# Gathered expert tokens in fifteen tiles of 512 and four of 256, with some low parts of weights moved to VectorE

## The chip, the cores and the metric

The kernel runs on one core of a Trainium2 chip. The metric is the device time of one execution in microseconds. Engines are named TensorE (PE in the profile, PEld for its weight loads), VectorE (DVE), ScalarE (ACT), GpSimd (POOL) and SyncE (SP). SBUF is the on-chip memory of 128 partitions, PSUM the banks that TensorE writes.

## The reference

One transformer layer on 4096 tokens (4 batches of 32 x 32) of 384 channels, in float32: an attention with relative position biases and 12 heads, and behind it a mixture of experts, which is what the change touches.

```python
x = x + conv_ref(_ln_c(x), Wq, bq, ...)          # attention
t = t + ffn_ref(_ln_t(t), shared_gate, ...)
# ffn_ref:
shared_out = _expert(x, shared_gate, shared_up, shared_down)   # silu(x@gw) * (x@uw) @ dw, 384 -> 768 -> 384
routing_probs = jax.nn.sigmoid(x @ router_w + routing_bias)    # 3 routed experts
scores, indices = jax.lax.top_k(routing_probs, 2)
scores = scores / scores.sum(axis=-1, keepdims=True)
...
combined = jnp.einsum('ebsh,bse->bsh', out_e, combine_w)
return shared_out + combined
```

Each token goes to two of three routed experts, so 8192 pairs of token and expert have to be worked out besides the shared expert's 4096.

## The kernel before

The function `attention` fills the first half of the time and `experts` the second. In `experts` the work is cut into blocks. Eight dense blocks (`DENSE`) of 512 tokens go through the shared expert; in them the router's logits, shares and counts are worked out too, and each pair of token and expert is written into a list of its expert in HBM (`slots`). Then come `FILLED` = 18 gathered tiles of 512 rows: 16 would hold the 8192 pairs, and two more are needed as each expert's list is filled up to whole tiles. `tile_map`, on VectorE, works out from the counts which rows of the lists (`list_at`) and which expert's weights (`weight_at`) each tile takes. Rows that no token fills point to a spare row.

Every matmul is done as three, on a high and a low part of each operand (`split_mm`), so all weights and activations are split: ScalarE writes the high part as a rounded copy (`high_part` for weights, `ws_hi`), and POOL subtracts it from the raw value (`low_part`, `ws_lo`, L1161). A block has `IT` = 6 steps. In a step TensorE makes the gate and up products of 128 inner columns for the 512 tokens (18 matmuls of 512 columns), then, in steps 0 and 1, transposes the next tile's tokens (L1517, six matmuls a step), then the down products of the step before (`down`, 12 matmuls of 384 columns, L1505 as all split matmuls). Between them ScalarE takes silu of the gate (L1280), VectorE multiplies with the up product (L1472), ScalarE copies the high part (L1287), VectorE subtracts for the low part (L1477), and only then may the down matmuls of that step run. In step 0 VectorE also takes the result of the block before from PSUM (`finish`, L1455, four pieces of 128 rows).

Each engine has its program written out in order and waits on semaphores. For a gathered tile `r` (block 8 + r):

- ScalarE makes the three high parts of the next tile's weights, pieces 0, 1, 2 (gate, up, down), at the end of steps 1, 2 and 3 (L1256). `ws_hi` and `ws_lo` hold two tiles; `raw`, into which the weights are fetched, holds one.
- POOL's program is, in this order, the token fetches of tile r + 2 (four indirect DMAs of 128 rows, L1186), then for each piece its low part and the fetch of the next weights into `raw` (L1166), and behind piece 0 the four indirect DMAs that add tile r - 1 to the output (`add_tile`, L1197). An indirect DMA is issued by POOL and takes its time there.
- TensorE waits for the low part of piece 0 and piece 1 before the gate and up matmuls of step 0, and for piece 2 before the first down matmuls of the block, which stand in step 1.

Before the first gathered tile POOL fetches all 18 lists, one DMA each (`fetch_list`, L1179). At the start of `experts`, POOL makes the shared weights' three low parts between the first `spread` (part of the normalisation of 512 tokens) and the second. The code of POOL's loop:

```python
for r in range(FILLED):
    if r + 2 < FILLED:
        fetch_tokens(r + 2)
    for m in range(PIECES):
        if r + 1 < FILLED:
            low_part(r + 2, m)
        if r + 2 < FILLED:
            fetch_weights(r + 2, m)
        if m == 0 and r:
            add_tile(r - 1)
add_tile(FILLED - 1)
```

Of the kernel before, what the change touches and what calls it, by code (L numbers as in the profile page):

```python
# [280 lines left out]
FILLED = 2 * DENSE + ROUTED - 1  # L281
# [674 lines left out]
def experts(nc, x_mid, bp, w_all, router_w, routing_bias, hn_rows, slots, out, bank):  # L956
    ctx = ExitStack()
    with ctx:
# [15 lines left out]
        above = sb("above", [P, P], BF16)  # L974
        all_ones = sb("all_ones", [P, P], BF16)
        RW = 4
        rw_raw = sb("rw_raw", [P, CK, RW])
# [27 lines left out]
        steps_i = sb("steps_i", [P, 8 + FILLED + FILLED + PIECES], I32)  # L1005
        steps_f = sb("steps_f", [P, 8 + FILLED + FILLED + PIECES])
        over = sb("over", [P, ROUTED, 8])
        tiles_of = sb("tiles_of", [P, ROUTED])
        until = sb("until", [P, 1])
        gap = sb("gap", [P, 2])  # L1010
# [8 lines left out]
        hundreds = steps_f[:, 0:8]  # L1019
        tile_no = steps_f[:, 8:8 + FILLED]  # L1020
        tile_row = steps_f[:, 8 + FILLED:8 + 2 * FILLED]
        piece_row = steps_f[:, 8 + 2 * FILLED:8 + 2 * FILLED + PIECES]
# [33 lines left out]
        ws_ready = sem("ws_ready")  # L1056
# [11 lines left out]
        T_AT = lambda B: (IT - 2, IT - 1) if B == DENSE else (0, 1)  # L1068
        route_at, count_at = [(0, 2), (1, 2), (1, 4)], [(0, 4), (1, 3), (1, 5)]
# [7 lines left out]
        tables = lambda: slots.rearrange("(r c) n -> r (c n)", c=QT)  # L1077

# [3 lines left out]
        def _(sp):  # L1082
# [39 lines left out]
            sp.wait_ge(y_out, FILLED * QT * 16)  # L1122
# [4 lines left out]
        def _(gp):  # L1127
# [10 lines left out]
            nc.gpsimd.iota(steps_i[:, 0:8], pattern=[[HALF, 8]], base=0, channel_multiplier=0)  # L1138
            nc.gpsimd.iota(steps_i[:, 8:8 + FILLED], pattern=[[1, FILLED]], base=0, channel_multiplier=0)
            nc.gpsimd.iota(steps_i[:, 8 + FILLED:8 + 2 * FILLED], pattern=[[P, FILLED]], base=0, channel_multiplier=1)  # L1140
            nc.gpsimd.iota(steps_i[:, 8 + 2 * FILLED:], pattern=[[P, PIECES]], base=PIECES * P, channel_multiplier=1)
# [17 lines left out]
            def low_part(n, m):  # L1159
                gp.wait_ge(ws_hid, n * PIECES + m + 1)  # L1160
                nc.gpsimd.tensor_tensor(ws_lo[:, n % 2, m, :], raw[:, m, :], ws_hi[:, n % 2, m, :].bitcast(F32),  # L1161
                                        ALU.subtract).then_inc(ws_ready, 1)

            def fetch_weights(r, m):
                gp.wait_ge(ws_ready, r * PIECES + m + 1)
                gp.indirect_dma_start(raw[:, m, :], None, w_all[:, :],  # L1166
                                      bass.IndirectOffsetOnAxis(ap=weight_at[:, r, m:m + 1], axis=0)).then_inc(raw_in[m], 16)
# [10 lines left out]
            def fetch_list(r):  # L1178
                gp.indirect_dma_start(listed[:, r].rearrange("p c n -> p (c n)"), None, tables(),  # L1179
                                      bass.IndirectOffsetOnAxis(ap=list_at[:, r:r + 1], axis=0)).then_inc(listed_in[min(r, 2)], 16)  # L1180

            def fetch_tokens(r):
                if r >= 2:
                    gp.wait_ge(t_full, (DENSE + r - 1) * QT)
                for c in range(QT):
                    gp.indirect_dma_start(ring[:, r % 2, c, :], None, hn_rows[:, :],  # L1186
                                          bass.IndirectOffsetOnAxis(ap=listed[:, r, c, 0:1], axis=0)).then_inc(y_in[r % 2], 16)

            def add_tile(r):
                gp.wait_ge(d_free, DENSE + r + 1)  # L1190
                if r == 0:
                    for n in range(RING):
                        gp.wait_ge(x_out[n], DENSE // RING * 16)
                else:
                    gp.wait_ge(y_out, r * QT * 16)
                for c in range(QT):
# [48 lines left out]
        def _(act):  # L1245
# [12 lines left out]
            def transposed(B, t):  # L1258
                act.wait_ge(t_full, B * QT + t + 1)
                nc.scalar.activation(hT_hi[:, B % 2, :, t * P:t * P + P],  # L1260
                                     columns(bank_of(B, t)[:, 0:C], CK), ACT.Copy).then_inc(t_hi, 1)
# [12 lines left out]
            for B in range(BLOCKS):  # L1274
                for i in range(IT):
# [4 lines left out]
                    nc.scalar.activation(gated[:, K % 2, :], g_ps[K % 2][:, :], ACT.Silu).then_inc(gated_done, 1)  # L1280
                    if B + 1 < BLOCKS and i in T_AT(B + 1):
                        for t in (2 * T_AT(B + 1).index(i), 2 * T_AT(B + 1).index(i) + 1):
                            transposed(B + 1, t)
# [3 lines left out]
                    nc.scalar.activation(hid_hi[:, K % 2, :], u_ps[K % 2][:, :], ACT.Copy).then_inc(hid_hid, 1)  # L1287
# [9 lines left out]
        def _(ve):  # L1297
# [31 lines left out]
            def transposed(B, t):  # L1329
                ve.wait_ge(t_hi, B * QT + t + 1)  # L1330
# [87 lines left out]
            def tile_map():  # L1418
                for e in range(ROUTED):
                    nc.vector.tensor_scalar(over[:, e, :], hundreds, taken[:, e:e + 1], float(-e * LIST), ALU.subtract, ALU.subtract)  # L1420
                ve.drain()
                nc.vector.tensor_scalar(over[:, :, :], over[:, :, :], 0.0, None, ALU.is_lt)
                ve.drain()
                nc.vector.tensor_reduce(tiles_of[:, :], over[:, :, :], AX.X, ALU.add)
                ve.drain()
                nc.vector.tensor_tensor(until[:, :], tiles_of[:, 0:1], tiles_of[:, 1:2], ALU.add)
                nc.vector.tensor_scalar(gap[:, :], tiles_of[:, 0:2], float(-P), float(LIST // QT), ALU.mult, ALU.add)
                ve.drain()
                nc.vector.tensor_scalar(beyond[:, 0, :], tile_no, tiles_of[:, 0:1], None, ALU.is_ge)
                nc.vector.tensor_scalar(beyond[:, 1, :], tile_no, until[:, 0:1], None, ALU.is_ge)  # L1430
                ve.drain()
                nc.vector.scalar_tensor_tensor(list_row[:, :], beyond[:, 0, :], gap[:, 0:1], tile_row, ALU.mult, ALU.add)
                nc.vector.tensor_tensor(later[:, :], beyond[:, 0, :], beyond[:, 1, :], ALU.add)
                ve.drain()
                nc.vector.scalar_tensor_tensor(list_row[:, :], beyond[:, 1, :], gap[:, 1:2], list_row[:, :], ALU.mult, ALU.add)
# [7 lines left out]
            def finish(B):  # L1443
# [4 lines left out]
                if r >= 2:  # L1448
                    ve.wait_ge(y_out, (r - 1) * QT * 16)
                for t in range(QT):  # L1450
# [11 lines left out]
            for t in range(QT):  # L1462
                transposed(0, t)
            add_bias(1)
            statistics(1)
            normalise(1)
            for B in range(BLOCKS):
                for i in range(IT):
# [3 lines left out]
                    nc.vector.tensor_tensor(u_ps[K % 2][:, :], u_ps[K % 2][:, :], gated[:, K % 2, :], ALU.mult).then_inc(hid_done, 1)  # L1472
                    if B + 1 < BLOCKS and i in T_AT(B + 1):
                        for t in (2 * T_AT(B + 1).index(i), 2 * T_AT(B + 1).index(i) + 1):
                            transposed(B + 1, t)
                    ve.wait_ge(hid_hid, K + 1)
                    nc.vector.tensor_tensor(hid_lo[:, K % 2, :], u_ps[K % 2][:, :], hid_hi[:, K % 2, :].bitcast(F32),  # L1477
# [9 lines left out]
                    if B + 2 < DENSE:  # L1487
# [11 lines left out]
        def _(pe):  # L1499
# [8 lines left out]
            def transpose(B, t):  # L1508
                ps = (g_ps, u_ps)[t % 2][(T_AT(B)[t // 2] + 1) % 2]
                r = B - DENSE  # L1510
                if r < 0:
                    pe.wait_ge(hn_ready, B * QT + t + 1)
                elif t == 0:
                    pe.wait_ge(y_in[r % 2], (r // 2 + 1) * QT * 16)
# [24 lines left out]
            def down(K):  # L1539
                B, i = divmod(K, IT)  # L1540
                c = max(B - DENSE + 1, 0) % 2
                if i == 0:
                    if B:
                        pe.wait_ge(d_free, B)
                    pe.wait_ge(ws_ready, max(B - DENSE + 1, 0) * PIECES + 3)
                pe.wait_ge(hid_ready, K + 1)
                w_hi, w_lo = columns(ws_hi[:, c, 2, :], IT), columns(ws_lo[:, c, 2, :], IT)
                for t in range(QT):
# [9 lines left out]
            for B in range(BLOCKS):  # L1558
                n = max(B - DENSE + 1, 0)
                c = n % 2  # L1560
                for i in range(IT):
                    K = B * IT + i
                    for m, ps, full in ((0, g_ps, g_full), (1, u_ps, u_full)):
                        if i == 0:
                            pe.wait_ge(ws_ready, n * PIECES + m + 1)
                            if m == 0:
                                pe.wait_ge(t_free, (B + 1) * QT)
                        if B + 1 < BLOCKS and i - 1 in T_AT(B + 1):
                            pe.wait_ge(t_free, (B + 1) * QT + 2 * T_AT(B + 1).index(i - 1) + m + 1)
# [7 lines left out]
                        elif K >= 2:  # L1577
# [3 lines left out]
                        split_mm(ps[K % 2][:, :], [(w_hi[:, q, cut], w_lo[:, q, cut], hT_hi[:, B % 2, q, :], hT_lo[:, B % 2, q, :])  # L1581
                                                   for q in range(CK)]).then_inc(full, 1)
                    if B + 1 < BLOCKS and i in T_AT(B + 1):
# [3 lines left out]
                        for t in (2 * T_AT(B + 1).index(i), 2 * T_AT(B + 1).index(i) + 1):  # L1587
# [57 lines left out]
```

## Time and profile before

| what | value |
|---|---|
| median of three runs | 2351.99 us (2350.94 to 2353.99) |
| the profiled execution | 2352.72 us |
| its span in the trace | 2350.9 us |
| mean granted TensorE clock | 0.964 |
| TensorE, POOL, VectorE, ScalarE busy | 94%, 66%, 54%, 43% |

Times in the trace are microseconds from the span's start. A row of the timeline gives start, length, engine, line, operation, output and inputs, and in brackets how long the engine was idle before and what ended that. The granted clock is a share of full speed: 1.00 is 2.4 GHz, 0.50 is 1.2 GHz. Matmuls overlap one another, so what one costs in a stream is read from the distance between starts, not from its length.

### The profile page before, as it was taken

What the parts mean: (1) busy time and instruction counts of PE and PEld (TensorE: products, weight loads), DVE (VectorE), ACT (ScalarE), POOL (GpSimd) and SP (SyncE); (2) the same over time, 40 slices, a digit from 0 to 9 for tenths busy, and PEclk for the clock granted to TensorE, in tenths of its full rate; (3) what the DMA queues carried; (4) which work ended last, traced back from release to release, by engine and by line L of the source; (5) the groups of instructions that cost most, each with busy time, mean ns of one, the idle gap of its engine ahead of it and who ended that gap; (6) DMA issues with size and microseconds to landing.
All of it is one profiled execution on the core that took longest, in us unless ns stands there. A gap on an engine that the chain in (4) does not pass through costs nothing. (4 is left out here: it accounts for less than half of the span.)

```text
span 2350.9 us, 31432 instructions
## 1 busy us (share of the span) xinstructions
PE 2203.5 (94%) x11224; PEld 1630.4 (69%) x11224; DVE 1271.5 (54%) x2215; ACT 1002.3 (43%) x1617; POOL 1543.8 (66%) x1115
## 2 busy tenths in 40 slices
PE   4799999999999999999964999999999999999997
PEld 3456556655666555666533888888788888888886
DVE  5567777778777777777724555543233323332322
ACT  2255555555555555555432222223334343434331
POOL 3288777887788778878873122116876777777672
PEclk8699999999999999999985999999999999999999
DMA  7444443653446434454105122114354444444432
GB/s 223 99 118 119 119 104 92 169 134 98 110 120 159 122 92 123 121 144 110 41 7 200 41 42 63 46 28 170 118 143 123 146 119 144 121 141 121 141 88 27
DMA packets 254795, 261.54 MB, mean 111 GB/s; under 512 B 121264, under 2 KB 213168, under 8 KB 247344
## 3 DMA queue, kind: packets, MB, share of 16 engines
q1 hardware_dynamic: 228496, 167.17, 26.7%
q0 software_dynamic: 25376, 92.17, 13.9%
q8 instruction: 90, 1.47, 0.3%
q14 instruction: 65, 0.53, 0.1%
q10 hardware_dynamic: 768, 0.20, 0.0%
HBM read 169.43 MB, written 89.84 MB: 110 GB/s over the span
## 5 line engine op out<-in xcount | busy, mean ns | idle before, releaser
L603 POOL TENSOR_TENSOR psum_acc<-psum_acc,PT 128x512 f32<-128x512 f32 x576 | 731.2, 1302 | 42.3 <-ACT PT L666 41.3
L666 ACT ACTIVATE PT<-bank 128x512 f32<-128x512 f32 x768 | 453.5, 599 | 485.5 <-PE bank L925 471.1
L785 DVE TENSOR_REDUCE nm<-bank 128x1 f32<-128x512 f32 x768 | 518.6, 686 | 197.9 <-PE bank L901 191.9
L1472 DVE TENSOR_TENSOR bank<-bank,gated 128x512 f32<-128x512 f32 x156 | 109.2, 700 | 565.8 <-PE bank L1505 565.6
L1505 PE MATMUL bank<-hT_hi,ws_hi 128*128 128x512 f32 x936 | 370.8, 396 | 22.5 <-POOL ws_lo L1161 17.5
L1161 POOL TENSOR_TENSOR ws_lo<-raw,ws_hi 128x2304 fp32r<-128x2304 f32 x57 | 304.0, 5346 | 121.9 <-ACT ws_hi L1256 121.6
L1505 PE MATMUL bank<-hT_lo,ws_hi 128*128 128x512 f32 x936 | 371.6, 397 | 0.0
L1505 PE MATMUL bank<-hT_hi,ws_lo 128*128 128x512 f32 x936 | 371.4, 397 | 0.0
L901 PE MATMUL bank<-K,Q 128*128 128x512 f32 x768 | 332.1, 441 | 12.5 <-DVE nm L785 8.5
L924 PE MATMUL bank<-Q,K 128*128 128x512 f32 x768 | 318.2, 414 | 2.5 <-ACT PT L666 2.4
L925 PE MATMUL bank<-Q,K 128*128 128x512 f32 x768 | 302.8, 394 | 0.0
L901 PEld LDWEIGHTS bank<-K,Q 128*128 128x128 f32 x768 | 147.2, 192 | 204.1 <-DVE nm L785 161.1
L1280 ACT ACTIVATE gated<-bank 128x512 f32<-128x512 f32 x156 | 93.3, 598 | 366.5 <-PE bank L1505 366.5
L603 POOL TENSOR_TENSOR psum_acc<-PT 128x512 f32<-128x512 f32 x96 | 125.4, 1315 | 188.2 <-ACT PT L666 186.6
L1505 PEld LDWEIGHTS bank<-hT_hi,ws_hi 128*128 128x128 f32 x936 | 179.0, 191 | 61.5 <-POOL ws_lo L1161 19.8
L1505 PE MATMUL bank<-ws_hi,hid_hi 128*128 128x384 f32 x624 | 217.8, 349 | 0.0
L1505 PE MATMUL bank<-ws_hi,hid_lo 128*128 128x384 f32 x624 | 213.2, 342 | 0.0
L1505 PE MATMUL bank<-ws_lo,hid_hi 128*128 128x384 f32 x624 | 212.2, 340 | 0.0
L1505 PEld LDWEIGHTS bank<-hT_hi,ws_lo 128*128 128x128 f32 x936 | 178.6, 191 | 38.3
L937 PE MATMUL bank<-PT,V 128*32 128x512 f32 x1536 | 204.6, 605 | 0.2 <-ACT PT L666 0.2
L1505 PEld LDWEIGHTS bank<-hT_lo,ws_hi 128*128 128x128 f32 x936 | 178.6, 191 | 34.2
L924 PEld LDWEIGHTS bank<-Q,K 128*128 128x128 f32 x768 | 145.1, 189 | 69.9 <-ACT PT L666 47.1
(181 smaller groups left out, 3071.6 us busy)
## 6 DMA issues: line engine op xcount, KB each, us to landing
g_rows<-g_flat SPq DMA_DIRECT2D x192, 128.0 KB, 3.9
Q<-q_rows SPq DMA_DIRECT2D x72, 256.0 KB, 3.8
K<-k_rows SPq DMA_DIRECT2D x72, 256.0 KB, 5.2
k_rows<-staging SPq DMA_DIRECT2D x24, 512.0 KB, 3.2
q_rows<-staging SPq DMA_DIRECT2D x24, 512.0 KB, 3.1
g_skewed<-g_rows SPq DMA_DIRECT2D x192, 64.0 KB, 2.4
out<-ring SPq DMA_DIRECT2D x9, 768.0 KB, 3.8
w_hi<-w_split SPq DMA_DIRECT2D x33, 192.0 KB, 3.3
```

Source lines behind the costliest of these rows:

```text
L603: nc.gpsimd.tensor_tensor(psum_acc[:, j, :], slot(s[1] - 1) if kt == 1 else psum_acc[:, j, :], slot(s[1]), ALU.add).then_inc(sum_done, 1)
L666: nc.scalar.activation(PT[:, n % PT_BUFS, :], st_ps[n % ST_BANKS][:, :], ACT.Exp).then_inc(exp_done, 1)
L785: nc.vector.tensor_reduce(nm[:, i % 2, i // 2:i // 2 + 1], mx_ps[i % 2][:, :], AX.X, ALU.max, negate=True).then_inc(mx_done, 1)
L901: mm(mx_ps[i % 2][:, :], Q[:, h, A, j, t * P:t * P + P], K[:, gi % 2, j, A, keys], start=True, stop=True).then_inc(mx_full, 1)
L924: mm(ps[:, :], K[:, gi % 2, j, A, keys], Q[:, h, A, j, :], start=True, stop=False)
L925: mm(ps[:, :], K[:, gi % 2, j, B, keys], Q[:, h, B, j, :], start=False, stop=True).then_inc(s_full, 1)
L937: last = mm(pv_ps[j * D:j * D + D, :], V[:, gi % 2, kt, j * D:j * D + D], PT[:, (HG * s[1] + j) % PT_BUFS, :], start=kt == 0, stop=kt == K ...
L1161: nc.gpsimd.tensor_tensor(ws_lo[:, n % 2, m, :], raw[:, m, :], ws_hi[:, n % 2, m, :].bitcast(F32), ALU.subtract).then_inc(ws_ready, 1)
L1280: nc.scalar.activation(gated[:, K % 2, :], g_ps[K % 2][:, :], ACT.Silu).then_inc(gated_done, 1)
L1472: nc.vector.tensor_tensor(u_ps[K % 2][:, :], u_ps[K % 2][:, :], gated[:, K % 2, :], ALU.mult).then_inc(hid_done, 1)
L1505: last = mm(out, a, c, start=first and n == 0, stop=final and n == len(ops) - 1)
```

## The change

The gathered tiles become `FULL` = 15 of 512 rows and `SHORT` = 4 of 256, 19 in all and 8704 rows in place of 9216. `parts(B)` says how many pieces of 128 rows a block has, 4 or 2, and every loop over pieces, every width and every semaphore count in tokens follows it. A short tile has the same six steps, with 256 columns in its gate and up matmuls and half as many down matmuls, transposes, evacuations, token fetches and additions; its weights are the same three pieces. `tile_map` gets longer, as it deals out the full tiles first and lists what is left in short ones; there is one list more to fetch.

`by_vector` names the low parts that VectorE makes instead of POOL: piece 0 of the shared weights, whole and behind the first transposes; and piece 0 of the last three short tiles, in two halves at the end of steps 1 and 2 of the short blocks before them. In those blocks POOL takes the pieces in the order 1, 0, 2, so the output additions come between the low parts of pieces 1 and 2. The semaphore `ws_ready` becomes one for each piece.

```diff
-FILLED = 2 * DENSE + ROUTED - 1
+FULL, SHORT = 2 * DENSE - 1, ROUTED + 1
+FILLED = FULL + SHORT
...
+        parts = lambda B: QT if B < DENSE + FULL else QT // 2
+        upto = lambda B: sum(parts(b) for b in range(B))
+        gathered = lambda r: (upto(DENSE + r) - upto(DENSE)) * 16
+        fetched = lambda r: sum(parts(DENSE + q) for q in range(r % 2, r + 1, 2)) * 16
+        by_vector = [(0, 0)] + [(n, 0) for n in range(FULL + 2, FILLED + 1)]
...
-        ws_ready = sem("ws_ready")
+        ws_ready = [sem(f"ws_ready{m}") for m in range(PIECES)]
...
+        turned = lambda B, i: [t for t in (2 * T_AT(B).index(i), 2 * T_AT(B).index(i) + 1) if t < parts(B)]
...
             spread(0)
-            for m in range(PIECES):
+            for m in range(1, PIECES):
                 low_part(0, m)
...
-                for m in range(PIECES):
-                    if r + 1 < FILLED:
+                for m in range(PIECES) if (r + 2, 0) not in by_vector else (1, 0, 2):
+                    if r + 1 < FILLED and (r + 2, m) not in by_vector:
                         low_part(r + 2, m)
...
+            def low_part(n, m, part, of):
+                cols = slice(part * PIECE // of, (part + 1) * PIECE // of)
+                ve.wait_ge(ws_hid, n * PIECES + m + 1)
+                op = nc.vector.tensor_tensor(ws_lo[:, n % 2, m, cols], raw[:, m, cols], ws_hi[:, n % 2, m, cols].bitcast(F32), ALU.subtract)
+                if part == of - 1:
+                    op.then_inc(ws_ready[m], 1)
...
             for t in range(QT):
                 transposed(0, t)
+            low_part(0, 0, 0, 1)
             add_bias(1)
...
+                    if i in (1, 2) and B > DENSE and (B - DENSE + 2, 0) in by_vector:
+                        low_part(B - DENSE + 2, 0, i - 1, 2)
...
-                for t in range(QT):
+                for t in range(parts(B)):
                     cols = slice(t * P, t * P + P)
...
-                        split_mm(ps[K % 2][:, :], [(w_hi[:, q, cut], w_lo[:, q, cut], hT_hi[:, B % 2, q, :], hT_lo[:, B % 2, q, :])
-                                                   for q in range(CK)]).then_inc(full, 1)
+                        cols = slice(0, parts(B) * P)
+                        split_mm(ps[K % 2][:, cols], [(w_hi[:, q, cut], w_lo[:, q, cut], hT_hi[:, B % 2, q, cols], hT_lo[:, B % 2, q, cols])
+                                                      for q in range(CK)]).then_inc(full, 1)
```

In `tile_map` 15 VectorE operations on eight levels, each closed by a drain, become 30 on thirteen.

## Rows read from the trace of the kernel before

**Rows 1.** The page, busy time: us (share of the span) and instructions of each engine.

```profile
PE 2203.5 (94%) x11224; PEld 1630.4 (69%) x11224; DVE 1271.5 (54%) x2215; ACT 1002.3 (43%) x1617; POOL 1543.8 (66%) x1115
```

**Rows 2.** The chain that ended last, from one block's first transposes: start us, us, what.

```profile
2184.40 0.66 PE bank L1517 x6
...
2223.06 0.66 PE bank L1517 x6
```

**Rows 3.** Timeline of TensorE through one step of a full block.

```profile
1850.04 0.33 PE L1505 MATMUL bank<-ws_hi,hid_hi 128*128 128x384 f32 x1
...
1852.15 0.39 PE L1505 MATMUL bank<-hT_hi,ws_hi 128*128 128x512 f32 x1
...
1856.27 0.33 PE L1505 MATMUL bank<-ws_hi,hid_hi 128*128 128x384 f32 x1
```

**Rows 4.** Timeline of TensorE: 256 columns on half the rows, and the router.

```profile
209.46 0.98 PE L875 MATMUL bank<-rel_g,staging 64*128 64x256 f32 x12
210.37 0.50 PE L924 MATMUL bank<-Q,K 128*128 128x512 f32 x1
...
1562.25 0.25 PE L1527 MATMUL bank<-rw,hT_hi 128*128 128x8 f32 x1
1562.36 0.25 PE L1528 MATMUL bank<-rw,hT_lo 128*128 128x8 f32 x1
```

**Rows 5.** Timeline of POOL in block 22.

```profile
2195.10 5.17 POOL L1161 TENSOR_TENSOR ws_lo<-raw,ws_hi 128x2304 fp32r<-128x2304 f32 x1 [6.71 <-ACT ws_hi L1256]
...
2201.80 1.61 POOL L1197 DMA_INDIRECT out<-ring,listed  x1 [0.31 <-issue]
...
2208.46 5.76 POOL L1161 TENSOR_TENSOR ws_lo<-raw,ws_hi 128x2304 fp32r<-128x2304 f32 x1
...
2215.52 5.17 POOL L1161 TENSOR_TENSOR ws_lo<-raw,ws_hi 128x2304 fp32r<-128x2304 f32 x1
```

**Rows 6.** Groups of VectorE and ScalarE, 1700 to 2340: xcount | busy us, mean ns.

```profile
L1472 DVE TENSOR_TENSOR bank<-bank,gated 128x512 f32<-128x512 f32 x99 | 69.3, 700 | 380.7 <-PE bank L1505 380.7
...
L1256 ACT ACTIVATE ws_hi<-raw 128x2304 fp32r<-128x2304 f32 x46 | 97.9, 2128 | 0.0
L1287 ACT ACTIVATE hid_hi<-bank 128x512 fp32r<-128x512 f32 x99 | 59.4, 600 | 150.1 <-DVE bank L1472 150.1
```

**Rows 7.** The tile raw, 1700 to 2300: its fetches.

```profile
DMA to landing us min/median/max: 5.7/5.9/7.6
```

**Rows 8.** POOL and TensorE ahead of full pace; then busy by engine, PEclk, DMA.

```profile
1658.99 0.94 POOL L1179 DMA_INDIRECT listed<-slots,list_at  x1 [0.31 <-issue]
...
1677.95 0.80 PE L1505 MATMUL bank<-hT_hi,ws_hi 128*128 128x512 f32 x1 [3.96 <-POOL ws_lo L1161]
...
1677.90:1681.30 3.40, 3.35 (x8) 2.67 (x9) 0.00 (x0) 0.00 (x0) 3.11 (x2) 0.50 0.37 108
```

**Rows 9.** Timeline of VectorE and POOL at the start of the experts.

```profile
1264.11 5.42 DVE L1307 TENSOR_TENSOR ring<-ring,bp_b 128x384 f32<-128x384 f32 x1
...
1263.86 15.66 POOL L1161 TENSOR_TENSOR ws_lo<-raw,ws_hi 128x2304 fp32r<-128x2304 f32 x3 [6.07 <-ACT ws_hi L1256]
...
1280.81 1.65 DVE L1323 TENSOR_SCALAR hn<-ring,mv,rstd 128x384 f32<-128x384 f32 x4 [9.02 <-POOL rstd L1157]
```

**Rows 10.** Timeline of VectorE and POOL at the end.

```profile
2336.06 2.19 DVE L1455 TENSOR_SCALAR ring<-bank,listed 128x384 f32<-128x384 f32 x4 [2.47 <-PE bank L1505]
2338.53 1.55 POOL L1197 DMA_INDIRECT out<-ring,listed  x1 [26.40 <-DVE ring L1455]
2340.39 1.56 POOL L1197 DMA_INDIRECT out<-ring,listed  x1 [0.30 <-issue]
```

**Rows 11.** Timeline of VectorE and TensorE around the tile map.

```profile
1583.22 0.50 DVE L1420 TENSOR_SCALAR over<-steps_f,taken 128x8 f32<-128x8 f32 x3
...
1587.86 0.69 DVE L1477 TENSOR_TENSOR hid_lo<-bank,hid_hi 128x512 fp32r<-128x512 f32 x1 [0.67 <-ACT hid_hi L1287]
...
1591.92 0.33 PE L1505 MATMUL bank<-ws_hi,hid_hi 128*128 128x384 f32 x1
```

More of the change, by code:

```diff
@@ L1004, in experts @@
         empty = sb("empty", [P, QT, 2], I32)
[L1005 to L1010, printed above, removed]
+        steps_i = sb("steps_i", [P, 2 * CHUNKS + 2 * FILLED + PIECES], I32)
+        steps_f = sb("steps_f", [P, 2 * CHUNKS + 2 * FILLED + PIECES])
+        over = sb("over", [P, ROUTED, 2, CHUNKS])
+        pieces_of = sb("pieces_of", [P, ROUTED])
+        pairs_of = sb("pairs_of", [P, ROUTED])
+        until = sb("until", [P, 3])
+        short_of = sb("short_of", [P, 2])
+        gap = sb("gap", [P, 4])
+        tmp = sb("gap_parts", [P, 4])
         beyond = sb("beyond", [P, 2, FILLED])
@@ L1121, in _ @@
             store_sum(DENSE - 1)
-            sp.wait_ge(y_out, FILLED * QT * 16)
+            sp.wait_ge(y_out, gathered(FILLED))
             for n in range(RING):
@@ L1178, in fetch_list @@
             def fetch_list(r):
-                gp.indirect_dma_start(listed[:, r].rearrange("p c n -> p (c n)"), None, tables(),
+                n = parts(DENSE + r)
+                gp.indirect_dma_start(listed[:, r, 0:n].rearrange("p c n -> p (c n)"), None, tables() if n == QT else short_tables(),
                                       bass.IndirectOffsetOnAxis(ap=list_at[:, r:r + 1], axis=0)).then_inc(listed_in[min(r, 2)], 16)
@@ L1183, in fetch_tokens @@
                 if r >= 2:
-                    gp.wait_ge(t_full, (DENSE + r - 1) * QT)
-                for c in range(QT):
+                    gp.wait_ge(t_full, upto(DENSE + r - 1))
+                for c in range(parts(DENSE + r)):
                     gp.indirect_dma_start(ring[:, r % 2, c, :], None, hn_rows[:, :],
@@ L1194, in add_tile @@
                 else:
-                    gp.wait_ge(y_out, r * QT * 16)
-                for c in range(QT):
+                    gp.wait_ge(y_out, gathered(r))
+                for c in range(parts(DENSE + r)):
                     gp.indirect_dma_start(out[:, :], bass.IndirectOffsetOnAxis(ap=listed[:, r, c, 0:1], axis=0),
@@ L1279, in _ @@
                         act.wait_ge(hid_done, K - 1)
-                    nc.scalar.activation(gated[:, K % 2, :], g_ps[K % 2][:, :], ACT.Silu).then_inc(gated_done, 1)
+                    n = parts(B) * P
+                    nc.scalar.activation(gated[:, K % 2, 0:n], g_ps[K % 2][:, 0:n], ACT.Silu).then_inc(gated_done, 1)
                     if B + 1 < BLOCKS and i in T_AT(B + 1):
-                        for t in (2 * T_AT(B + 1).index(i), 2 * T_AT(B + 1).index(i) + 1):
+                        for t in turned(B + 1, i):
                             transposed(B + 1, t)
@@ L1419, in tile_map @@
                 for e in range(ROUTED):
-                    nc.vector.tensor_scalar(over[:, e, :], hundreds, taken[:, e:e + 1], float(-e * LIST), ALU.subtract, ALU.subtract)
+                    nc.vector.tensor_scalar(over[:, e].rearrange("p a n -> p (a n)"), hundreds, taken[:, e:e + 1], float(-e * LIST),
+                                            ALU.subtract, ALU.subtract)
                 ve.drain()
-                nc.vector.tensor_scalar(over[:, :, :], over[:, :, :], 0.0, None, ALU.is_lt)
+                nc.vector.tensor_scalar(over[:, :, :, :], over[:, :, :, :], 0.0, None, ALU.is_lt)
@@ new lines, in tile_map @@
+                nc.vector.tensor_scalar(pairs_of[:, 2:3], until[:, 0:1], -1.0, float(FULL), ALU.mult, ALU.add)
+                ve.drain()
+                nc.vector.scalar_tensor_tensor(short_of[:, :], pairs_of[:, 0:2], -2.0, pieces_of[:, 0:2], ALU.mult, ALU.add)
+                nc.vector.tensor_tensor(tmp[:, 0:2], pairs_of[:, 1:3], pairs_of[:, 0:2], ALU.subtract)
+                nc.vector.tensor_scalar(gap[:, 0:2], pairs_of[:, 0:2], float(-P), float(LIST // QT), ALU.mult, ALU.add)
+                ve.drain()
@@ new lines, in tile_map @@
+                nc.vector.tensor_tensor(until[:, 1:2], short_of[:, 0:1], short_of[:, 1:2], ALU.add)
+                nc.vector.scalar_tensor_tensor(tmp[:, 2:4], tmp[:, 0:2], 2.0, short_of[:, :], ALU.mult, ALU.subtract)
+                nc.vector.tensor_scalar(beyond[:, 0, 0:FULL], tile_no[:, 0:FULL], pairs_of[:, 0:1], None, ALU.is_ge)
+                nc.vector.tensor_scalar(beyond[:, 1, 0:FULL], tile_no[:, 0:FULL], until[:, 0:1], None, ALU.is_ge)
+                nc.vector.tensor_scalar(beyond[:, 0, FULL:], tile_no[:, FULL:], short_of[:, 0:1], None, ALU.is_ge)
@@ new lines, in tile_map @@
+                ve.drain()
+                nc.vector.tensor_scalar(beyond[:, 1, FULL:], tile_no[:, FULL:], until[:, 1:2], None, ALU.is_ge)
+                nc.vector.tensor_scalar(gap[:, 2:4], tmp[:, 2:4], float(P), float(2 * LIST // QT), ALU.mult, ALU.add)
+                nc.vector.tensor_scalar(until[:, 2:3], pairs_of[:, 0:1], float(2 * P), None, ALU.mult)
+                ve.drain()
+                nc.vector.tensor_scalar(list_row[:, FULL:], tile_row[:, FULL:], until[:, 2:3], None, ALU.add)
@@ L1436, in tile_map @@
+                nc.vector.scalar_tensor_tensor(list_row[:, 0:FULL], beyond[:, 1, 0:FULL], gap[:, 1:2], list_row[:, 0:FULL], ALU.mult, ALU.add)
+                ve.drain()
+                nc.vector.scalar_tensor_tensor(list_row[:, FULL:], beyond[:, 1, FULL:], gap[:, 3:4], list_row[:, FULL:], ALU.mult, ALU.add)
                 nc.vector.tensor_scalar(later[:, :], later[:, :], float(PIECES * P), None, ALU.mult)
@@ L1448, in finish @@
                 if r >= 2:
-                    ve.wait_ge(y_out, (r - 1) * QT * 16)
-                for t in range(QT):
+                    ve.wait_ge(y_out, gathered(r - 1))
+                for t in range(parts(B)):
                     if r < 0:
@@ L1544, in down @@
                         pe.wait_ge(d_free, B)
-                    pe.wait_ge(ws_ready, max(B - DENSE + 1, 0) * PIECES + 3)
+                    pe.wait_ge(ws_ready[2], max(B - DENSE + 1, 0) + 1)
                 pe.wait_ge(hid_ready, K + 1)
                 w_hi, w_lo = columns(ws_hi[:, c, 2, :], IT), columns(ws_lo[:, c, 2, :], IT)
-                for t in range(QT):
+                for t in range(parts(B)):
                     cols = slice(t * P, t * P + P)
@@ L1586, in _ @@
                             pe.wait_ge(hid_ready, K)
-                        for t in (2 * T_AT(B + 1).index(i), 2 * T_AT(B + 1).index(i) + 1):
+                        for t in turned(B + 1, i):
                             transpose(B + 1, t)
```

68 lines of the change are left out of this document (38 added, 30 removed).

## The prediction

> **What bounds the kernel now.** I read the page first: TensorE is busy 94% of the span, POOL 66%, VectorE 54% [rows 1], but those are means over an attention half and an expert half. The chain that ended last is then the view to read: through the gathered tiles it is nothing but matmuls and transposes, and a block (one tile) repeats every 2223.06 - 2184.40 = 38.66 us without a wait [rows 2]. So full blocks are bound by TensorE, and fewer columns there are worth time, as long as no other engine takes over. Which one would is read from POOL's timeline inside a block [rows 5] and from the durations of ScalarE and VectorE [rows 6].
>
> One step of a block is 18 matmuls of 512 columns, 1852.15 to 1856.27, 4.12 us (0.229 each), and 12 of 384 columns, 1850.04 to 1852.15, 2.11 us (0.176 each) [rows 3]. Block number 22 (gathered tile 14, the last full one after the change) begins one such half step before the transposes at 2184.40, at 2180.28. I count time from there. The last block's result is taken from PSUM from 2336.06 [rows 10], at 155.8, and the span ends at 170.6.
>
> **A short tile on TensorE.** The trace has no 128-row matmul of 256 columns. From below: the router's 8-column matmuls, each with its own 128x128 weights, start 0.11 us apart, so the weight load alone costs that. From above: twelve matmuls of 256 columns, in pairs on half the rows, take 0.91 us from their first start to the next matmul, 0.152 a pair [rows 4]. Between: the line through 0.229 and 0.176 gives 0.123 at 256 columns. I take 0.12, on the line and nearer the weight load. A short step is then 18 x 0.12 + 6 x 0.176 = 2.16 + 1.05 = 3.21 us instead of 6.23, and a short block 6 x 3.21 + 0.66 for six transposes = 19.9 instead of 38.66. With TensorE alone, four short tiles in place of three full ones would put the last result at 120.2 instead of 155.8: block 22 loses one group of transposes (38.0), the first short block still holds a full tile's last 12 matmuls and waits about 0.4 for four evacuations (21.4), two of 19.9, and a last one of 21.0 with the drain of its final step.
>
> **POOL in a short tile.** A tile brings three weight pieces whatever its length. In a full block POOL's chain is [rows 5]: low part 0 from 2195.10 for 5.17, a weight fetch, four additions to the output from 2201.80, low part 1 until 2214.22 (12.42 us from the first addition), low part 2 until 2220.69. It starts 14.8 into the block and is 1.7 late of the block's end, 9 us before anyone needs it. In a short block it cannot hide. The change gives piece 0 to VectorE in blocks 23 to 25 and orders the rest: low part 1, fetch 1, fetch 0, additions, low part 2, fetch 2. Low part 1 can't start before ScalarE's high part 1 in step 2, and the down matmuls of the next block's step 1 need low part 2.
>
> In numbers, block 23 starts at 38.0. Step 0 takes 2.16 + 0.66 + 2.11, so step 1's gate and up end at 45.1. VectorE is then done with four evacuations (45.4) and multiplies, ScalarE copies (46.25) and makes high part 0 (2.12 us by rows 6, to 48.4). VectorE's first half of the low part follows. No row has this shape. In proportion to the 0.70 of 512 columns [rows 6], 1152 columns cost 1.58, without the fixed share some 1.2; I take 1.4, so it ends at 49.8, and step 2's multiply, due at 48.7, waits 1.1 behind it. Copy, high part 1: 52.8. (256-column steps on these engines I take at 0.43 and 0.40, between half of 0.70 and 0.60 and the whole.) POOL's low part 1 runs 52.9 to 58.1. Two fetches follow (one takes 1.53 from low part to addition, a second 1.25, as a list fetch with the idle time before it [rows 8]), then four additions of full tile 14 and low part 2, 12.42: 73.3. TensorE reaches the down matmuls that need it at 59.4 + 2.16 + 0.66 + 1.05 + 2.16 = 65.4. It stands still for 7.9 us.
>
> From 73.3 the loop is closed by POOL: down matmuls and the next gate and up (3.2), the clock (below, 1.7), multiply, copy and high part 1 (3.3 with the hand-overs), low part 1 (5.2), two fetches (2.8), two additions and low part 2 (12.42 - 2 x 1.86 = 8.7): 98.2. The third time round there are no fetches left: 120.5. From there TensorE has one down group, four steps, the wait for the last low part of the hidden values (0.7) and the last group: 1.05 + 12.84 + 0.7 + 1.05, so 136.1. That is 19.7 less than 155.8; POOL takes back 16 of the 35.6.
>
> The clock: after a wait of 3.96 us the granted clock was 0.50 for 3.4 us, eight matmuls where sixteen fit [rows 8], that is the 1.2 GHz level and 1.7 lost. I charge that twice, after the stalls of about 8 and 3 us.
>
> Fetched weights land after 5.9 us, at most 7.6 [rows 7]; high part 0 of the next tile is due 6 us or more after its fetch everywhere above, so I charge nothing; each microsecond beyond would stall ScalarE and all behind it.
>
> **VectorE's halves and POOL's port.** At 1264.11 one VectorE addition of two SBUF operands took 5.42 us, just while POOL's low part ran from 1263.86 [rows 9]: the later one stood for the whole of the earlier. The new halves have two SBUF operands too. Half 2 starts right after step 2's hidden low part, 1.6 us before POOL's low part 1 may begin, so it goes first. Half 1 of blocks 24 and 25 meets POOL's low part 2 and stands, but at that moment TensorE waits for the same low part. I charge nothing on the path.
> The Trainium skill, SBUF — State Buffer, section Who interferes with whom, has this as a rule: a VectorE instruction with two SBUF inputs and a GpSimd instruction that reads SBUF block each other for a whole instruction, issue order deciding. The 5.42 agrees. By that rule alone, six halves standing 5.2 us each on the path would cost 31 us.
>
> **The rest.** End: two multiplies fewer of four (2.19 in all) and two additions fewer at 1.86 [rows 10]: -4.8. One more list fetch at 1.25, on a POOL chain that TensorE waits for (3.96 at 1677.95) [rows 8]: +1.25. The longer tile map: thirteen levels of small VectorE operations instead of eight, about 5 x 0.26 + 10 x 0.1 = 2.3 us. It ends in a hidden low part that was done at 1588.55 and is needed at 1591.92 [rows 11]: 3.4 us of cover, so nothing; without cover it would cost the 2.3. The first low part: VectorE makes it from about 1263.9 to 1266.5, POOL then needs 2 x 5.2 instead of 3 x 5.2. But the second transposes wait for statistics that come after four two-operand additions on VectorE, which ran before POOL's first low part and now queue behind it; one stood 5.4 already [rows 9]. If POOL wins each turn, they end after its second low part, and the normalised rows at 1280.81 come 1.5 later; if VectorE keeps its turn, 0.7 earlier. I take +1.5, as POOL won over the fourth addition in that row.
>
> **Sum.** -19.7 - 4.8 + 1.25 + 1.5 = -21.7. Against the profiled execution's 2352.72 (span 2350.9) that is 2331.0; it stands 0.7 above the median of the runs, so I forecast 2330 (2322 to 2338 for this case, from 0.112 to 0.152 per matmul and halves of 1.2 to 1.6).
>
> **Rivals.**
> POOL does not bind, chance 0.12: if additions or low parts overlap more than in a full block, TensorE's own 120.2 holds: -35.6 - 4.8 + 2.75, so 2314. Against it, the order in which POOL issues is fixed and its 5.2 and 1.86 hardly vary in the rows.
> VectorE's halves collide with POOL on the path, chance 0.11: if half 2 falls behind POOL's low part, VectorE stands up to 5.2 us with the next step's multiply queued behind it, and ScalarE and TensorE follow. One or two such hits give 2335 to 2341. From the fifth hit on (21.7 / 5.2 = 4.2) it is slower; all six give 2330 + 31 = 2361. For it speaks the 5.42; against it, the order of the two in a step. I give 0.02 to the slower end. This is the case that the skill's port rule, SBUF — State Buffer, would make.
> Width does not pay, chance 0.04: if a 256-column matmul costs 0.229, short steps take 5.17, TensorE binds, the last result comes at 166.9 and the time is 2352 + 11.1 - 4.8 + 2.75 = 2361. Rows 4 speak against it.
> The number of columns is fixed when the kernel is built, so that the tiles are not shorter at all is no case.
>
> **How the numbers follow.** Forecast 0.73, the rivals 0.12, 0.11 and 0.04. The range 2316 to 2344 leaves out most of the 2314 case and the slow ends, and takes in single collisions and a weight landing that is late once per block. A measurement here tells about 0.2% (5 us) from no change: faster 0.91, same 0.03, slower 0.06.
>
> **What would show it.** Matmuls of 256 columns starting 0.12 apart. TensorE waiting for POOL's low part once in each of the last three blocks, about 8, 3 and 1.4 us. Granted clock 0.5 after the first. Short blocks of about 21, 30, 25 and 22 us. Additions at the end: two. Full blocks at 38.66 still. The forecast falls if the waits in short blocks are for something else (weights landing, VectorE's halves), or if the 0.12 is not met.

## The result and the profile after

The changed kernel took 2330.2 us (median of four runs, 2327.52 to 2334.74) against 2352.19 us: a ratio of 0.9908, 95% interval 0.989 to 0.9926. Beside later experiments it was timed again at 2331.05 (ratio 0.9909, 0.9896 to 0.9923). The forecast was 2330, in 2316 to 2344. The profiled execution took 2328.66, with a span of 2326.9, 24.0 less than before.

The page after: busy time of each engine, then the granted clock in the 40 slices. TensorE lost 36.5 us of busy time, POOL 11.3 [rows 1].

```profile
PE 2167.0 (93%) x11248; PEld 1608.1 (69%) x11248; DVE 1284.2 (55%) x2241; ACT 1002.7 (43%) x1628; POOL 1532.5 (66%) x1113
...
PEclk8699999999999999999995999999999999999999
```

The chain that ended last in the kernel after. Block 22's transposes stand at 2185.41, 1.0 later than in [rows 2]; the next blocks' at 2221.43 and 2242.72. Full blocks still repeat every 38.65 us (2146.59 to 2185.24 in TensorE's timeline). Up to 2246.63 the chain is TensorE, but for 2.2 us from 2224.21 in which it goes through VectorE's evacuations (left out below). Then come 7.22 us in which TensorE stood, and from 2260 on it runs through ScalarE and POOL.

```profile
2185.41 0.66 PE bank L1568 x6
2186.06 35.37 PE bank L1556 x180
2221.43 0.66 PE bank L1568 x6
...
2246.63 7.22 issue
2253.85 5.73 PE bank L1556 x24
2260.35 2.13 ACT ws_hi L1274
2262.55 5.18 POOL ws_lo L1178
```

TensorE's timeline in blocks 23 and 24. The 18 matmuls of 256 columns start from 2224.03 to 2226.06, 0.119 apart, where 512 columns took 0.229 [rows 3]. The wait is in front of the down matmuls of block 24's step 1; the view doesn't name its releaser, but POOL's row that ends just before does.

```profile
2224.03 0.28 PE L1556 MATMUL bank<-hT_hi,ws_hi 128*128 128x256 f32 x1
2224.15 0.28 PE L1556 MATMUL bank<-hT_lo,ws_hi 128*128 128x256 f32 x1
...
2226.06 0.28 PE L1556 MATMUL bank<-hT_hi,ws_lo 128*128 128x256 f32 x1
...
2253.85 0.66 PE L1556 MATMUL bank<-ws_hi,hid_hi 128*128 128x384 f32 x1 [7.22 <-issue]
```

POOL's timeline in blocks 23 and 24, and at the end (before: [rows 5], [rows 10]). Low part 1 from 2233.49, additions from 2241.45, low part 2 from 2248.12 to 2253.75: TensorE goes on 0.1 us later. The end has two additions.

```profile
2233.49 5.17 POOL L1178 TENSOR_TENSOR ws_lo<-raw,ws_hi 128x2304 fp32r<-128x2304 f32 x1 [8.39 <-ACT ws_hi L1274]
...
2241.45 1.62 POOL L1215 DMA_INDIRECT out<-ring,listed  x1 [0.30 <-issue]
...
2248.12 5.63 POOL L1178 TENSOR_TENSOR ws_lo<-raw,ws_hi 128x2304 fp32r<-128x2304 f32 x1
2254.02 1.82 POOL L1183 DMA_INDIRECT raw<-in_experts,weight_at  x1 [0.27 <-POOL ws_lo L1178]
...
2318.50 1.56 POOL L1215 DMA_INDIRECT out<-ring,listed  x1 [13.70 <-DVE ring L1502]
2320.36 1.55 POOL L1215 DMA_INDIRECT out<-ring,listed  x1 [0.31 <-issue]
```

VectorE's timeline at the start of the experts (before: [rows 9]), in block 24 and at the end. The bias additions (L1326) now take 11.75 us in all. In block 24 the first half of the low part stands 3.95 us beside POOL's low part 2, the second takes 1.35.

```profile
1265.49 2.56 DVE L1356 TENSOR_TENSOR ws_lo<-raw,ws_hi 128x2304 fp32r<-128x2304 f32 x1 [1.45 <-ACT ws_hi L1274]
1267.96 11.75 DVE L1326 TENSOR_TENSOR ring<-ring,bp_b 128x384 f32<-128x384 f32 x4
...
2251.02 3.95 DVE L1356 TENSOR_TENSOR ws_lo<-raw,ws_hi 128x1152 fp32r<-128x1152 f32 x1 [3.04 <-ACT ws_hi L1274]
...
2260.83 1.35 DVE L1356 TENSOR_TENSOR ws_lo<-raw,ws_hi 128x1152 fp32r<-128x1152 f32 x1
...
2317.08 1.14 DVE L1502 TENSOR_SCALAR ring<-bank,listed 128x384 f32<-128x384 f32 x2 [1.41 <-PE bank L1556]
```

The four short blocks: busy by engine, then granted clock, DMA share and GB/s. They take 21.1, 29.7, 24.9 and 22.0 us; the second and third also have less than full clock.

```profile
2219.30:2240.40 21.10, 20.96 (x156) 20.76 (x156) 10.33 (x19) 11.08 (x17) 11.25 (x7) 1.00 0.25 95
2240.40:2270.10 29.70, 22.48 (x152) 22.19 (x152) 12.38 (x19) 11.32 (x18) 22.88 (x12) 0.83 0.57 163
2270.10:2295.00 24.90, 21.89 (x154) 21.60 (x153) 9.99 (x19) 11.31 (x17) 16.78 (x8) 0.93 0.50 156
2295.00:2317.00 22.00, 20.54 (x149) 19.77 (x147) 6.35 (x15) 4.61 (x12) 9.32 (x4) 1.00 0.28 35
```

### The profile page after: what moved, and what is told of

Read it like the earlier page. It is cut to its first block and busy times, and to the rows that moved or that the text cites. A ratio compares the mean times of both kernels' runs of the same rounds, so it can differ in the third digit from the quotient of the medians.

```text
span 2326.9 us, 31540 instructions
## 1 busy us (share of the span) xinstructions
PE 2167.0 (93%) x11248; PEld 1608.1 (69%) x11248; DVE 1284.2 (55%) x2241; ACT 1002.7 (43%) x1628; POOL 1532.5 (66%) x1113
## 5 line engine op out<-in xcount | busy, mean ns | idle before, releaser
L1521 DVE TENSOR_TENSOR bank<-bank,gated 128x512 f32<-128x512 f32 (+1 forms) x162 | 106.9, 660 | 531.8 <-PE bank L1556 525.1
L1556 PE MATMUL bank<-hT_hi,ws_hi 128*128 128x512 f32 (+1 forms) x972 | 369.6, 380 | 19.2 <-POOL ws_lo L1178 9.5
L1556 PE MATMUL bank<-hT_lo,ws_hi 128*128 128x512 f32 (+1 forms) x972 | 369.7, 380 | 0.0
L1556 PE MATMUL bank<-hT_hi,ws_lo 128*128 128x512 f32 (+1 forms) x972 | 369.3, 380 | 0.0
L1299 ACT ACTIVATE gated<-bank 128x512 f32<-128x512 f32 (+1 forms) x162 | 91.7, 566 | 350.7 <-PE bank L1556 350.7
L1556 PEld LDWEIGHTS bank<-hT_hi,ws_hi 128*128 128x128 f32 x972 | 186.5, 192 | 54.4 <-POOL ws_lo L1178 11.4
L1556 PE MATMUL bank<-ws_hi,hid_hi 128*128 128x384 f32 x600 | 210.3, 350 | 11.8 <-issue 11.3
L1556 PEld LDWEIGHTS bank<-hT_lo,ws_hi 128*128 128x128 f32 x972 | 186.4, 192 | 30.1
L1556 PE MATMUL bank<-ws_hi,hid_lo 128*128 128x384 f32 x600 | 205.4, 342 | 0.0
L1556 PE MATMUL bank<-ws_lo,hid_hi 128*128 128x384 f32 x600 | 204.4, 341 | 0.0
```

The costliest lines, as they stand in the source:

```text
L1299: nc.scalar.activation(gated[:, K % 2, 0:n], g_ps[K % 2][:, 0:n], ACT.Silu).then_inc(gated_done, 1)
L1521: nc.vector.tensor_tensor(u_ps[K % 2][:, 0:n], u_ps[K % 2][:, 0:n], gated[:, K % 2, 0:n], ALU.mult).then_inc(hid_done, 1)
L1556: last = mm(out, a, c, start=first and n == 0, stop=final and n == len(ops) - 1)
```

## Experiments

Each ratio is to the kernel before as it was timed beside that run. Theory A is the prediction's: in short blocks the loop through POOL sets the pace, by what stands between a tile's high parts and its last low part. The rivals: VectorE's halves or late weights cause the waits; VectorE's relief of POOL is what makes short tiles pay. The stage that tells them apart is read in each trace from the first transpose of block 22 to the start of the last evacuation ("stage"), since the time before it varies from one execution to the next: in seven traces whose code is the same up to block 22 its first transpose starts between 2185.24 and 2189.82.

| kernel | time, us | ratio to before (95%) | stage, us |
|---|---|---|---|
| before | 2352.19 | 1 | 151.8 |
| the change | 2330.2 | 0.9908 (0.989 to 0.9926) | 131.8 |
| the change, timed again | 2331.05 | 0.9909 (0.9896 to 0.9923) | 132.3 |
| pool_all | 2333.82 | 0.9919 (0.9906 to 0.9933) | 134.4 |
| adds_last | 2320.67 | 0.9863 (0.9848 to 0.9878) | 120.7 |
| two_pieces | 2320.26 | 0.9864 (0.9849 to 0.9879) | 119.8 |
| two_apart | 2313.04 | 0.9835 (0.9822 to 0.9849) | 116.1 |
| late_halves | 2332.71 | 0.9915 (0.99 to 0.993) | 132.3 |
| pool_start | 2330.14 (one run) | | 131.9 |
| bias_first | 2327.35 | 0.9896 (0.9881 to 0.9911) | 132.1 |
| best | 2301.75 | 0.9779 (0.9766 to 0.9792) | 116.2 |
| best_apart | 2295.07 | 0.976 (0.9747 to 0.9773) | 116.1 |

**pool_all: POOL makes every low part of the short tiles.**

```diff
-        by_vector = [(0, 0)] + [(n, 0) for n in range(FULL + 2, FILLED + 1)]
+        by_vector = [(0, 0)]
```

> Takes VectorE's halves out of the short blocks: POOL makes all three low parts there, in the order 0, additions, 1, 2. Theory A (in a short block the loop through POOL and TensorE sets the pace, and what counts is how much POOL does between a tile's high parts and its last low part): worked out with the changed kernel's own durations, the pieces come earlier by one step (piece 0 can start after step 1, not step 2) and POOL does 5.2 us more per tile, so TensorE waits about 7 us for piece 1 and 1.5 for piece 2 in the second short block, then about 2 and 1.4, then 0.6 and 1.2; the end moves by less than 3 us, so 2330 within 3. Theory B (POOL's relief by VectorE is what makes short tiles pay): each of three blocks gets 5.2 us longer, 2345.

The stage got 2.6 us longer and the time about 3, where theory B wanted 15. TensorE waits for piece 1 instead of piece 2, 6.75 and 3.47 us, as this view of its timeline shows, and 2.06 the third time; the waits of 1.2 to 1.5 for piece 2 did not come. The edit also takes the order back to 0, 1, 2, so the run weighs halves and order together. POOL's first low part of a short block starts 44.1 us after block 22's first transpose here and 48.3 in the change, as in the order 1, 0, 2 it waits for a later high part: that takes back most of the 5.2 us that VectorE's halves save it.

```profile
2250.03 0.58 PE L1556 MATMUL bank<-hT_hi,ws_hi 128*128 128x256 f32 x1 [6.75 <-POOL ws_lo L1178]
2275.99 0.58 PE L1556 MATMUL bank<-hT_hi,ws_hi 128*128 128x256 f32 x1 [3.47 <-POOL ws_lo L1178]
```

**adds_last: the output additions behind low part 2 in short blocks.**

```diff
-                    if m == 0 and r:
+                    if r and m == (0 if (r + 2, 0) not in by_vector else 2):
                         add_tile(r - 1)
```

> In the short blocks the output additions are issued behind low part 2 instead of between low parts 1 and 2; nothing else changes. Theory A (additions stand in the way of low part 2): the first wait of 7.5 us in the second short block goes to under 1, the next are about 1 and 3, none in the last; about 11 us less, 2319. Rival (the waits come from weights landing late or from VectorE's halves standing behind POOL): no change, 2330.

The stage fell by 11.1 us, as worked out, and the time by 10. The wait of 7.2 us is gone; what is left are these two on TensorE (expected 1 and 3). In POOL's rows low part 2 follows the fetches at once. So the additions were what held low part 2 back, and the wait was for neither weights nor VectorE.

```profile
2267.88 0.39 PE L1556 MATMUL bank<-hT_hi,ws_hi 128*128 128x256 f32 x1 [1.59 <-POOL ws_lo L1178]
...
2275.54 0.41 PE L1556 MATMUL bank<-ws_hi,hid_hi 128*128 128x384 f32 x1 [2.40 <-issue]
```

```profile
2238.07 5.18 POOL L1178 TENSOR_TENSOR ws_lo<-raw,ws_hi 128x2304 fp32r<-128x2304 f32 x1 [8.39 <-ACT ws_hi L1274]
...
2245.75 5.16 POOL L1178 TENSOR_TENSOR ws_lo<-raw,ws_hi 128x2304 fp32r<-128x2304 f32 x1
...
2252.44 1.62 POOL L1215 DMA_INDIRECT out<-ring,listed  x1 [0.30 <-issue]
```

**two_pieces: VectorE makes pieces 0 and 1, POOL adds first and makes piece 2.**

```diff
+        by_vector = [(0, 0)] + [(n, m) for n in range(FULL + 2, FILLED + 1) for m in (0, 1)]
...
+                short = (r + 2, 0) in by_vector
+                if short:
+                    add_tile(r - 1)
...
+                    if i in (1, 2, 3, 4) and B > DENSE and (B - DENSE + 2, 0) in by_vector:
+                        low_part(B - DENSE + 2, (i - 1) // 2, (i - 1) % 2, 2)
```

> In the short blocks VectorE makes pieces 0 and 1 in halves of steps 1 to 4 and POOL issues the additions first and makes piece 2 alone. Theory A: nothing that TensorE needs is late but a wait of some 2 us at the last block, where VectorE's half in step 4 meets POOL's low part 2 at the port; short blocks of about 20 us, 14 us less than the changed kernel, 2316. Rival (the twelve halves stand behind POOL's low parts or VectorE becomes the bound): no gain or a loss, 2330 or more.

The stage fell by 12 us and the time by 10, 4 short of the number. The one wait left is the one foretold: VectorE's half stands 4.86 us beside POOL's low part from 2279.22, and TensorE waits 1.80 for it. The four executions spread from 2316.92 to 2323.43.

```profile
2280.72 4.86 DVE L1359 TENSOR_TENSOR ws_lo<-raw,ws_hi 128x1152 fp32r<-128x1152 f32 x1
...
2279.22 5.15 POOL L1178 TENSOR_TENSOR ws_lo<-raw,ws_hi 128x2304 fp32r<-128x2304 f32 x1 [4.68 <-ACT ws_hi L1277]
...
2285.64 0.39 PE L1559 MATMUL bank<-hT_hi,ws_hi 128*128 128x256 f32 x1 [1.80 <-DVE ws_lo L1359]
```

**two_apart: as two_pieces, with POOL waiting for VectorE's last half.**

```diff
+                    if short and m == 2:
+                        gp.wait_ge(ws_ready[1], r + 3)
```

> As the kernel in which VectorE makes pieces 0 and 1 of the short tiles, but POOL waits for VectorE's last half before its low part 2 in the last round too, where the half stood 4.86 us behind it. Theory A with the port (the later of the two stands for the whole of the earlier, and here it is on the path): the half takes 1.4, TensorE's wait of 2.1 us and the half clock behind it go, from block 22's transposes to the last evacuation 116 instead of 119.8, and the time 3 to 4 us less, 2317. Rival (that wait has another cause): 119.8 stays.

The stage is 116.1, as expected, and no wait of TensorE over 0.35 us is left in it: what the prediction worked out for TensorE alone (120.2 from the block's start, 4.1 of them ahead of the transposes). The time fell by 7 rather than 3 to 4; in the two profiled executions 3.7 of 5.9 are the stage and 2.1 lie ahead of block 22, where both run the same code. A half beside POOL cost on this path what it made TensorE wait (1.80), and the half clock behind it: in two_pieces the granted clock was 0.5 from about 2286.75 to 2290.2, 3.4 us, of which half is lost.

```profile
2278.72 1.35 DVE L1361 TENSOR_TENSOR ws_lo<-raw,ws_hi 128x1152 fp32r<-128x1152 f32 x1
...
2280.15 5.17 POOL L1178 TENSOR_TENSOR ws_lo<-raw,ws_hi 128x2304 fp32r<-128x2304 f32 x1 [7.74 <-DVE ws_lo L1361]
```

**late_halves: the change with VectorE's halves in steps 2 and 3.**

```diff
-                    if i in (1, 2) and B > DENSE and (B - DENSE + 2, 0) in by_vector:
-                        low_part(B - DENSE + 2, 0, i - 1, 2)
+                    if i in (2, 3) and B > DENSE and (B - DENSE + 2, 0) in by_vector:
+                        low_part(B - DENSE + 2, 0, i - 2, 2)
```

> The changed kernel with VectorE's halves at the end of steps 2 and 3 instead of 1 and 2, so that the second half starts behind POOL's low part 1. Theory A: it stands some 4 to 5 us in each of three blocks, but TensorE waits longer than that for low part 2 anyway, so the time stays at 2330 within 3. Rival of the prediction (VectorE's halves colliding with POOL cost what they stand): 3 to 5 us per block, 2340 or more.

Three halves took 4.88 us each, as the row shows for the first, and the stage is 0.4 us longer, no more than in the change timed again. The collision is there and hidden: TensorE now waits 1.08, 1.06 and 1.08 us for the hidden low part that queues behind the half, and for low part 2 it waits 6.13, 2.51 and 0.72 instead of 7.22, 3.01 and 1.11.

```profile
2238.01 4.88 DVE L1356 TENSOR_TENSOR ws_lo<-raw,ws_hi 128x1152 fp32r<-128x1152 f32 x1
...
2236.49 5.18 POOL L1178 TENSOR_TENSOR ws_lo<-raw,ws_hi 128x2304 fp32r<-128x2304 f32 x1 [7.82 <-ACT ws_hi L1274]
2241.94 1.78 POOL L1183 DMA_INDIRECT raw<-in_experts,weight_at  x1 [0.27 <-POOL ws_lo L1178]
```

**pool_start: the first low part of the shared weights back on POOL** (`low_part(0, 0)` in POOL's loop again, VectorE's call left out).

> Gives the shared weights' first low part back to POOL; the short tiles stay as changed. Theory A (at the start the four additions of the bias queue behind POOL's low parts when VectorE makes the first one): from the first transposes to the second transposes 22.9 us as before the change instead of 23.8, the time within the noise of the changed kernel (1 us less by the sum). Rival (VectorE's low part pays at the start): more than 23.8.

First to second transposes: 1262.51 to 1285.33, 22.8 us, against 1260.12 to 1283.91, 23.8, in the change and in all seven traces with its start. That part of the change costs 1 us at its place.

**bias_first: another order at the start.**

```diff
+            add_bias(1)
             low_part(0, 0, 0, 1)
-            add_bias(1)
...
+            low_part(0, 1)
             spread(1)
+            low_part(0, 2)
```

> The changed kernel with the start in another order: VectorE adds the bias of the second 512 tokens ahead of the first low part, and POOL normalises them ahead of the third low part. Theory A (at the start the bias additions queue behind POOL's low parts): from the first transposes to the second transposes 17.7 us instead of 23.8, and 6 us less in all, 2324. Rival (something else sets the second transposes): 23.8 and 2330.

20.1 us instead of 17.7, and 3 us in the time: a miss by half. The row shows why: the bias additions no longer queue, but the first normalising operation, with a single tensor operand, stood 4.49 us beside POOL's low part from 1274.44.

```profile
1275.23 4.49 DVE L1342 TENSOR_SCALAR hn<-ring,mv,rstd 128x384 f32<-128x384 f32 x1 [4.69 <-DMA hn_rows<-hn]
...
1274.44 5.06 POOL L1178 TENSOR_TENSOR ws_lo<-raw,ws_hi 128x2304 fp32r<-128x2304 f32 x1
```

**best and best_apart: two_apart with the new start and the list fetches inside POOL's loop; best_apart also waits before the third low part.**

```diff
-            for r in range(2, FILLED):
-                fetch_list(r)
-            gp.wait_ge(listed_in[2], (FILLED - 2) * 16)
+            fetch_list(2)
             for r in range(FILLED):
                 if r + 2 < FILLED:
+                    gp.wait_ge(listed_in[2], (r + 1) * 16)
                     fetch_tokens(r + 2)
+                if r + 3 < FILLED:
+                    fetch_list(r + 3)
...
             spread(1)
+            gp.wait_ge(hn_ready, 2 * QT)          # best_apart alone
             low_part(0, 2)
```

> Pieces 0 and 1 of the short tiles on VectorE with POOL waiting for them, the new order at the start, and the list fetches of tiles 3 on moved one by one into POOL's loop, which takes 21 us of list fetches off the POOL chain that TensorE waits for at the second gathered tile (1.5 and 4.3 us and 3.4 us at half clock). By theory A: 2317 - 6 - 7, so 2304.

> The fastest kernel so far, with POOL waiting at the start until VectorE has normalised the second 512 tokens before it begins its third low part. With the bias first, the first of VectorE's four normalising operations (one tensor operand, float32, SBUF to SBUF) took 4.49 us beside that low part. If it stood at the port like the two-operand ones: 0.5 us, second transposes 17.7 us after the first instead of 20.2, and 2 to 3 us less, 2299. If it was late for another reason: 20.2 and 2302.

best took 2301.75 where 2304 was expected. TensorE's waits at the second gathered tile (1.12 and 3.96 us in the profiled execution of the change, where the expectation has 1.5 and 4.3) are gone, and from the first gathered tile's transposes to block 22's it takes 561.3 us, where nine traces with the change's list fetches take 568.1 to 569.8. In best_apart the four normalising operations take 1.65 together and the second transposes come 17.6 us after the first, as expected; the time fell by 6.7, more than the 2 to 3 expected. At 2295.07 it is 2.4% faster than the kernel before.

The expectation left out the clock. In best TensorE stood 2.30 us ahead of the second transposes, and in the 48.36 us from them on the granted clock was 0.89, some 5 us lost; in best_apart it did not stand there, and the clock was 1.00 (kernel before: 0.93, the change: 0.94). The second row below is best's, the third best_apart's, in the form of the rows of the short blocks above. From the second transposes to the first gathered tile's best takes 335.8 us and best_apart 329.4. Each is one execution.

```profile
1274.27 1.65 DVE L1349 TENSOR_SCALAR hn<-ring,mv,rstd 128x384 f32<-128x384 f32 x4 [4.68 <-DMA hn_rows<-hn]
...
1281.64:1330.00 48.36, 46.60 (x221) 40.48 (x222) 22.78 (x71) 12.98 (x22) 9.35 (x10) 0.89 0.19 47
...
1276.34:1324.70 48.36, 47.05 (x244) 40.96 (x243) 24.27 (x72) 13.45 (x23) 14.15 (x11) 1.00 0.23 58
```

**change_again: the changed kernel once more.**

> The changed kernel once more, beside the others on one chip: 2330 within 3, as before.

2331.05, with waits of 7.23, 2.92 and 1.08 us.

## Why the prediction was right

Times from block 22's start (2181.29 after, 2180.28 before).

| step | forecast | measured |
|---|---|---|
| 256-column matmul | 0.12 | 0.119 |
| VectorE's half of a low part | 1.4 | 1.36 |
| low part 2 ready, three times | 73.3, 98.2, 120.5 | 72.5, 97.9, 119.9 |
| TensorE's waits | 7.9, about 3, 1.4 | 7.2, 3.0, 1.1 |
| last evacuation | 136.1 | 135.8 |
| end of span | 146.1 | 145.6 |
| before block 22 | +2.75 | +1.0 in this execution |

By the forecast TensorE's own work allowed 35.6 less, of which POOL takes 16. two_apart, with next to no wait left, has a stage 35.7 shorter than the kernel before (151.8 to 116.1), and the change one 20.0 shorter, so POOL took 15.7. adds_last shows what of it: 11.1 were the additions between the low parts. The tail lost 5.0 where 4.8 was forecast.

The mechanism was right, and the median's nearness to the number (0.2 us) is luck: the four executions span 7.2 us, and smaller errors cancel, the waits being shorter than forecast and the loss of clock larger.

**Mis-sized.** Of the terms ahead of block 22 the start, forecast at +1.5, came to +0.9 (22.9 to 23.8 us between transposes): POOL did win over the first two additions, each standing 5.4, but the last two ran at once. The list fetch at +1.25 was not measured alone; from the first gathered tile's transposes to block 22's the kernel before takes 567.4 us and the nine traces named above 0.7 to 2.4 more. So the sum of the two, +2.75, is not contradicted by the +1.0 of the table: that execution was 1.5 below the median, and the medians (-22.0), less the stage (-20.0) and the tail (-5.0), leave about +3. The clock after the first wait: 0.5 for 10.2 us, 5.1 of them after TensorE went on, so 2.6 lost and not 1.7. The longer tile map took 5.5 us instead of 3.1, and the low part behind it ended at 1591.09 where TensorE needed it at 1592.08: hidden, with 1 us left.

**A miss that was hidden.** The forecast charged nothing for weights, as they were to land after 5.9 us, at most 7.6. Piece 0's, fetched at 2240.21, landed 8.6 us later, and ScalarE stood for such fetches 1.35 us in block 24 and 0.74 in block 25. TensorE stood for low part 2 beyond them, until 2253.85 and 2279.26, so the price on the path was nothing here; in adds_last the wait in block 25 was 3.04.

```profile
2248.87 2.12 ACT L1274 ACTIVATE ws_hi<-raw 128x2304 fp32r<-128x2304 f32 x1 [1.35 <-DMA raw<-in_experts,weight_at]
```

**Half a miss.** Half 1 was to stand beside POOL's low part 2 in blocks 24 and 25. In block 24 it did, 3.95 us; in block 25 it came after its end and took 1.36. Neither was on the path.

The rivals: POOL does bind (adds_last). Collisions of VectorE's halves with POOL occur; in the change (block 24, 3.95 us) and in late_halves they were hidden, and they cost when nothing hides them (two_pieces against two_apart). Width pays (0.119).

## What to carry to other kernels

When tiles shrink, list per tile what doesn't shrink with them, here three low parts of weights on POOL, and follow that engine's program order through one tile: the operation in front of the one that is waited for (here output additions) is the price, and moving it was worth as much as half the change. Moving work to a less busy engine gains little while what is waited for still stands behind the same operations: VectorE's halves, with the order that came with them, were worth 2.6 us of the stage (pool_all). Where an operation of one engine stands beside another's, and the later of the two is on the path, a wait that keeps them apart pays: it was worth 3.7 us in two_apart.

## What the runs showed of the hardware

Not only VectorE operations with two tensor operands in SBUF stand beside POOL's subtraction: a float32 tensor_scalar from SBUF to SBUF took 4.49 us instead of 0.47 (bias_first), and 1.65 for four once POOL waited (best_apart). The Trainium skill, SBUF — State Buffer, section Who interferes with whom, says that copy, cast and tensor_scalar can run in modes that take both port pairs and then contend with GpSimd; the trace agrees with 4.49.

POOL's DMA issues grew when they began while a half of VectorE's low part was running: a weight fetch took 1.82 (the change, 2254.02) and 1.78 (late_halves, 2241.94) where [rows 5] and the others have it at 0.94 to 1.00, and an addition 1.95 to 2.51 where it otherwise takes 1.55 to 1.63. An issue that had begun before the half did not grow: the weight fetch at 2279.62 in the change took 1.00, though a half ran from 2280.04. It held for every such issue of the short blocks, but for four additions (one each in two_pieces, two_apart, best and best_apart) that began with some 0.13 us of the half left and took 1.55.
